# Pairwise field interactions with second operands held as quads of half-fields, and products folded before the reduction

**Trace summary.** One profiled execution on the slowest core, in us unless ns is written; L12 is line 12 of the kernel. 1 busy time (PEld: TensorE's weight loads), 2 busy tenths in 40 slices (PEclk: granted clock), 3 DMA queues, 4 the chain that ended last, 5 costly groups with the idle time before them and its releaser, 6 DMA issues.

```text
span 458.9 us, 9807 instructions
## 1 busy us (share of the span) xinstructions
PE 436.6 (95%) x4320; PEld 288.6 (63%) x4320; DVE 304.2 (66%) x291; ACT 35.5 (8%) x61; POOL 242.1 (53%) x260
## 2 busy tenths in 40 slices
PE   3977999999999999999999999999999999999997
PEld 1545566676667767676676666776767676764443
DVE  0046567787778787888787878888788788780000
ACT  1200010000010000000000000000000000001113
POOL 5777777777777777777777777777000000000000
PEclk9859899999999999999999999999999999999999
DMA  5226253444444443444444435444343233000000
GB/s 171 73 71 186 76 159 109 120 118 104 113 98 120 119 128 108 122 119 124 114 117 122 120 96 141 119 121 118 76 116 93 70 97 105 8 1 1 1 0 0
DMA packets 28670, 44.47 MB, mean 97 GB/s; under 512 B 6834, under 2 KB 7602, under 8 KB 28628
## 3 DMA queue, kind: packets, MB, share of 16 engines
q1 hardware_dynamic: 20436, 35.44, 25.9%
q0 software_dynamic: 8192, 8.40, 9.9%
HBM read 43.82 MB, written 0.00 MB: 95 GB/s over the span
## 4 chain that ended last, share of the span: by engine, by line
PE 85%; POOL 6%; DVE 4%; issue 3%; DMA 1%; ACT 0%; DVEq 0%
PE banks L644 48%; PE row_sums L569 25%; POOL gathered L367 6%; PE banks L593 6%; DVE products L480 3%; PE banks L604 3%; PE banks L548 3%; DMA gathered<-in_tbl,ids_sb 1%; DMA ids_sb<-in_ids 0%; PE banks L616 0%; ACT fields L413 0%; DVE products L486 0%; DVEq L202 0%; DVE fields L497 0%; DVEq L469 0%
## 5 line engine op out<-in xcount | busy, mean ns | idle before, releaser
L480 DVE TENSOR_TENSOR products<-banks,fields 128x1024 f32<-128x1024 f32 x232 | 269.2, 1216 | 73.1 <-PE banks L644 73.1
L367 POOL DMA_INDIRECT gathered<-in_tbl,ids_sb x256 | 241.9, 945 | 80.3 <-issue 76.2
L644 PE MATMUL banks<-fields,kernels 64*128 64x256 f32 x2048 | 250.8, 391 | 4.0 <-DVE products L480 3.0
L644 PEld LDWEIGHTS banks<-fields,kernels 64*128 64x128 f32 x2048 | 191.8, 189 | 60.1 <-issue 25.7
L569 PE MATMUL row_sums<-products,selector 128*32 128x256 f32 x1984 | 121.2, 385 | 0.0
L569 PEld LDWEIGHTS row_sums<-products,selector 128*32 128x32 f32 x1984 | 58.4, 110 | 52.1 <-issue 11.4
L382 ACT ACTIVATE fields<-banks 128x256 f32<-128x256 f32 (+1 forms) x28 | 18.4, 658 | 231.6 <-PE banks L548 231.5
L593 PE MATMUL banks<-sums,w_head 128*128 128x512 f32 x64 | 27.9, 594 | 0.0
L548 PE MATMUL banks<-identity_sb,gathered 128*128 128x128 f32 x128 | 20.6, 291 | 7.4 <-DMA gathered<-in_tbl,ids_sb 7.1
L548 PEld LDWEIGHTS banks<-identity_sb,gathered 128*128 128x128 f32 x128 | 14.0, 144 | 17.9 <-issue 13.8
L593 PEld LDWEIGHTS banks<-sums,w_head 128*128 128x128 f32 x64 | 12.1, 190 | 15.2 <-issue 15.2
(11 more groups left out here) (18 smaller groups left out, 19.8 us busy)
## 6 DMA issues: line engine op xcount, KB each, us to landing
kernels<-in_kernel_stream SPq DMA_DIRECT2D x128, 256.0 KB
gathered<-in_tbl,ids_sb POOLq DMA_INDIRECT x256, 2.7
fields<-in_w_top SPq DMA_DIRECT2D x1, 512.0 KB, 4.5
fields<-in_w_rows SPq DMA_DIRECT2D x1, 512.0 KB, 4.5
w_top_sb<-in_w_top SPq DMA_DIRECT2D x1, 512.0 KB
ids_sb<-in_ids SPq DMA_DIRECT2D x1, 128.0 KB, 2.0
identity_sb<-in_identity SPq DMA_DIRECT2D x1, 64.0 KB, 4.8
sums<-in_dense_t SPq DMA_DIRECT2D x4, 16.0 KB
```

The source lines that it names most:

```text
L367: nc.gpsimd.indirect_dma_start(gathered[:, GATHER_COLS // P * cell + t, EMB * odd:EMB * (odd + 1)], None, tables[field], bass.IndirectOffs ...
L480: nc.vector.tensor_tensor(made.rearrange("p (u c) w -> p u c w", c=2), inner[:, :, :, :], second.to_broadcast([P, 2, 2, width]), ALU.mult) ...
L644: last = matmul(bank_pair(FILL_OF_STEP[k])[:, chunk, width * i:width * (i + 1)], kernels[rows, load % KERNEL_SLOTS, at:at + P], fields[row ...
```

**Starting point.**

| what | value |
|---|---|
| median of 3 runs | 460.65 us (460.29 to 461.19) |
| profiled execution, time / span of its trace | 460.73 us / 458.9 us |
| TensorE matmuls busy | 436.6 us (95%) |
| VectorE busy | 304.2 us (66%) |
| GpSimd busy | 242.1 us (53%) |
| ScalarE busy | 35.5 us (8%) |
| chain that ended last | TensorE 85%, GpSimd 6%, VectorE 4% |
| mean granted TensorE clock | 0.981 of full |

**Task.**

```python
e = jnp.stack([tbl_f[ids[:, f]] for f in range(32)], axis=1)          # 1024 x 32 x 64
rows, cols = np.triu_indices(32, k=1)                                  # 496 pairs
p, q = e[:, rows, :], e[:, cols, :]
pij = jnp.einsum('bpe,dpe,bpd->bp', p, kernel, q)                      # kernel: 64 x 496 x 64
z = pij @ W.T + b                                                      # 256 wide
h = jnp.concatenate([z, dense_ctx], axis=1)                            # 272 wide
h = jnp.maximum(h @ W_top1 + b_top1, 0.0)                              # 512 wide
h = jnp.maximum(h @ W_top2 + b_top2, 0.0)                              # 256 wide
y = h @ W_top3
```

**Patch.** A step's second operand is now a quad, four fields of which each takes 32 partitions: even elements of the four embeddings in one tile, odd elements in another (`quads_sb`). The step's moving operands are the two fields of one pair, and the two weight blocks of a step give the even and the odd half of the outputs for all four second fields. So the products of the two halves have the same layout and may be added (folded) elementwise before the reduction over partitions. A folded group (two steps) is reduced by four column matmuls, an unfolded one by eight. Steps per piece go from 66 to 64 with the same number of interaction matmuls. Groups whose serial number is 98 or more (27 of quads, in the last piece) are folded by GpSimd behind its gathers, every fourth quad group of the second to fourth pieces before that (15 in all) by VectorE; the others, and pairs within a quad, are not folded. Reductions of folded groups come later (4 or 6 steps after the fill, not 3). In the first piece the quads are made by 28 extra transposes on TensorE with strided input and a second ScalarE copy; in the others, SyncE moves them out of `pairs_sb` by eight transfers of 64 KB per take (96 in all), and the takes stand some batches ahead of their first use. `row_sums` holds three row tiles in one bank and the fourth in the other. The head's first matmuls no longer wait for the bias vectors.

```diff
+QUADS = FIELDS // 4
+SPLIT = EMB // 2
 PAIR_ORDER = tuple(range(FPAIRS - 1, -1, -1))
-PIECES = ((0, 256), (256, 256), (512, 256), (768, 256))
-TILE_PAIRS = []
-for _at, _m in enumerate(PAIR_ORDER):
-    if _at % 4 == 3:
-        _a, _b, _c, _d = PAIR_ORDER[_at - 3:_at + 1]
-        TILE_PAIRS.append([("lone", _c, _d), ("lone", _a, _b)])
-    TILE_PAIRS += [[("full", _m, _n)] for _n in PAIR_ORDER[:_at]]
-GROUPS = len(TILE_PAIRS) // 2
-UNITS, GROUP_UNITS = [], []
-for _g in range(GROUPS):
-    GROUP_UNITS.append([])
-    for _q, _units in enumerate(sorted(TILE_PAIRS[2 * _g:2 * _g + 2], key=lambda units: (len(units), units[0][2]))):
-        for _i, _unit in enumerate(_units):
-            GROUP_UNITS[-1].append((len(UNITS), 2 * _q + _i))
-            UNITS.append(_unit)
-POSITIONS = 16
-ROW_TILES = -(-GROUPS // POSITIONS)
+QUAD_ORDER = tuple(range(QUADS - 1, -1, -1))
+QUAD_FIELDS = (2, 3, 0, 1)
+WIDTH = 256
+PIECES = BATCH // WIDTH
+TILES_A_PIECE = WIDTH // P
+QUAD_STEPS = [[("quad", _m, _q)] for _at, _m in enumerate(PAIR_ORDER) for _q in QUAD_ORDER[:_at // 2]]
+INNER_STEPS = []
+for _half in (QUAD_ORDER[0:4], QUAD_ORDER[4:8]):
+    for _two in (_half[1::-1], _half[3:1:-1]):
+        INNER_STEPS += [[(kind, 2 * q, 2 * q + 1) for q in _two] for kind in ("full", "lone")]
+GROUP_STEPS = 2
+QUAD_GROUPS = len(QUAD_STEPS) // GROUP_STEPS
+_quads = [("quads", k) for k in range(QUAD_GROUPS)]
+_inners = [("inners", k) for k in range(len(INNER_STEPS) // GROUP_STEPS)]
+GROUP_ORDER = _quads[:1] + _inners[:1] + _quads[1:6] + _inners[1:2] + _quads[6:26] + _inners[2:] + _quads[26:]
+GROUPS = len(GROUP_ORDER)
...
+POOL_FOLDS_FROM = 98
+FOLDED_BY = {}
+for _piece in range(PIECES):
+    for _g, (_kind, _k) in enumerate(GROUP_ORDER):
+        if _kind == "quads":
+            if GROUPS * _piece + _g >= POOL_FOLDS_FROM:
+                FOLDED_BY[_piece, _g] = "pool"
+            elif _piece > 0 and _k % 4 == 0:
+                FOLDED_BY[_piece, _g] = "dve"
+FOLDS = {engine: [group for group, by in FOLDED_BY.items() if by == engine] for engine in ("dve", "pool")}
+LAGS = {None: 3, "dve": 4, "pool": 6}
+BATCHES = [(piece, (g, g + 1)) for piece in range(PIECES) for g in range(0, GROUPS, 2)]
+BATCH_END = [GROUP_END[piece, groups[-1]] for piece, groups in BATCHES]
 REDUCE_AFTER = {}
-for _b, _end in enumerate(BATCH_END):
-    REDUCE_AFTER.setdefault(min(_end + LAG, len(STEPS) - 1), []).append(_b)
-CELL = 2 * HALF
-CELLS = 8
-CELL_OF_GROUP, CELL_FREE = {}, {}
-_next, _holder = 0, [-1] * CELLS
-for _piece, (_, _width) in enumerate(PIECES):
-    for _g in range(GROUPS):
-        _count = 4 * _width // CELL
-        _cells = range(_next, _next + _count)
-        CELL_OF_GROUP[_piece, _g] = _next
-        CELL_FREE[_piece, _g] = max(_holder[c] for c in _cells)
-        for _c in _cells:
-            _holder[_c] = BATCH_OF_GROUP[_piece, _g]
-        _next = (_next + _count) % CELLS
+_after = 0
+for _b, (_piece, _groups) in enumerate(BATCHES):
+    _after = max(_after, BATCH_END[_b] + max(LAGS[FOLDED_BY.get((_piece, g))] for g in _groups))
+    REDUCE_AFTER.setdefault(min(_after, len(STEPS) - 1), []).append(_b)
...
+GROUP_BUFFERS = 6
+GROUP_COLS = GROUP_STEPS * BANK_COLS
+def buffer_of(piece, g):
+    return (GROUPS * piece + g) % GROUP_BUFFERS
+def batch_that_frees(piece, g):
+    old = GROUPS * piece + g - GROUP_BUFFERS
+    return old // 2 if old >= 0 else None
...
+TAKE_LEAD = {1: (1, 0, 0, 0), 2: (3, 2, 1, 1), 3: (5, 2, 2, 1)}
 TAKES_BEFORE_STEP, TAKES_BEFORE_SUMS = {}, {}
 for _k, (_piece, _pairs) in enumerate(TAKES):
     _first = min(first_step(_piece, m) for m in _pairs)
-    if _piece == 0 and len(_pairs) == 1:
+    if _piece == 0:
         if _k > 0:
-            TAKES_BEFORE_STEP.setdefault(max(0, _first - 1), []).append(_k)
+            TAKES_BEFORE_STEP.setdefault(_first - (_k > 4), []).append(_k)
     else:
-        TAKES_BEFORE_SUMS.setdefault(max(k for k in REDUCE_AFTER if k < _first), []).append(_k)
+        _sums = [k for k in sorted(REDUCE_AFTER) if k < _first]
+        TAKES_BEFORE_SUMS.setdefault(_sums[-1 - TAKE_LEAD[_piece][_k % len(TAKE_LEAD[_piece])]], []).append(_k)
...
+QUADS_BEFORE_LOAD = {}
+for _k, (_piece, _pairs) in enumerate(TAKES):
+    if _piece > 0:
+        _load = next(load for load in range(KERNEL_SLOTS, LOADS)
+                     if FILL_OF_STEP[last_step_of_load(load - KERNEL_SLOTS)] > FILL_OF_TAKE[_k])
+        QUADS_BEFORE_LOAD.setdefault(_load, []).append(_k)
+QUADS_A_TAKE = BANK_COLS // WIDTH // 2
...
+        def quad_products(piece, g):
+            return products[:, buffer_of(piece, g), :].rearrange("p (d i c w) -> p d i c w", d=2, i=GROUP_STEPS, c=2)
+        def quad_tile(piece, g, part, block):
+            first = part * BANK_COLS + block * WIDTH
+            return products[:, buffer_of(piece, g), first:first + WIDTH]
+        def inner_products(piece, g, i, first, count):
+            at = i * BANK_COLS + first * WIDTH
+            return products[:, buffer_of(piece, g), at:at + count * WIDTH].rearrange("p (t w) -> p t w", w=WIDTH)
+        def both_parts(piece, g):
+            return [products[:, buffer_of(piece, g), BANK_COLS * part:BANK_COLS * (part + 1)] for part in range(2)]
+        def sums_bank(tile):
+            return row_sums[:, tile // (ROW_TILES - 1), 0:WIDTH]
...
+            def move_quads(k):
+                piece, pairs = TAKES[k]
+                home = piece % 2
+                quads = slice(pairs[0] // 2, pairs[-1] // 2 + 1)
+                if piece >= 2 and k == TAKE_OF_PAIR[piece, PAIR_ORDER[0]]:
+                    sp.wait_ge(product_ready, len(PIECE_STEPS) * (piece - 1))
+                sp.wait_ge(take_copied, k + 1)
+                for place, field in enumerate(QUAD_FIELDS):
+                    for part in range(2):
+                        first = EMB * (field % 2)
+                        sp.dma_start(quads_sb[SPLIT * place:SPLIT * (place + 1), home, quads, part, :],
+                                     pairs_sb[first + part:first + EMB:2, home,
+                                              pairs[0] + field // 2:pairs[-1] + 1:2, :]
+                                     ).then_inc(quads_moved[pairs[0] // 2 // QUADS_A_TAKE], 16)
             for load in range(KERNEL_SLOTS, LOADS):
+                for k in QUADS_BEFORE_LOAD.get(load, []):
+                    move_quads(k)
                 sp.wait_ge(filled, FILL_OF_STEP[last_step_of_load(load - KERNEL_SLOTS)] + 1)
                 load_kernels(load)
...
+            for piece, g in FOLDS["pool"]:
+                first, second = both_parts(piece, g)
+                pool.wait_ge(product_ready, GROUP_END[piece, g] + 1)
+                nc.gpsimd.tensor_tensor(first, first, second, ALU.add).then_inc(group_folded["pool"], 1)
...
+                nc.scalar.activation(pairs_sb[:, home, pairs[0]:pairs[-1] + 1, :],
+                                     flat_bank_pair(FILL_OF_TAKE[k])[:, 0:count * WIDTH].rearrange(
+                                         "p (m w) -> p m w", w=WIDTH), ACT.Copy).then_inc(take_copied, 1)
+                if piece == 0 and completes_quad(pairs):
+                    nc.scalar.activation(quads_sb[:, 0, pairs[0] // 2, :, :],
+                                         flat_bank_pair(FILL_OF_TAKE[k])[:, WIDTH:3 * WIDTH].rearrange(
+                                             "p (d w) -> p d w", w=WIDTH), ACT.Copy).then_inc(quad_taken, 1)
...
+            def fold(piece, g):
+                first, second = both_parts(piece, g)
+                dve.wait_ge(product_ready, GROUP_END[piece, g] + 1)
+                nc.vector.tensor_tensor(first, first, second, ALU.add).then_inc(group_folded["dve"], 1)
...
+                if kind == "quad":
+                    if piece == 0:
+                        dve.wait_ge(quad_taken, QUADS - n)
                     else:
-                        if n == last_n:
-                            second = fields[:, n:n + 1, cols].unsqueeze(2)
-                        else:
-                            second = fields[:, n:last_n + 1:last_n - n, cols].unsqueeze(2)
-                        nc.vector.tensor_tensor(made.rearrange("p (u c) w -> p u c w", c=2), inner[:, :, :, :],
-                                                second.to_broadcast([P, 2, 2, width]), ALU.mult
-                                                ).then_inc(product_ready, 1)
+                        dve.wait_ge(quads_moved[n // QUADS_A_TAKE], 16 * 8 * piece)
+                    second = quads_sb[:, home, n, :, :].unsqueeze(2)
+                    nc.vector.tensor_tensor(quad_products(piece, g)[:, :, i, :, :], inner[:, :, :, :],
+                                            second.to_broadcast([P, 2, 2, WIDTH]), ALU.mult
...
+                before = (piece, g - 1) if g > 0 else (piece - 1, GROUPS - 1)
+                if i == 0 and FOLDED_BY.get(before) == "dve":
+                    fold(*before)
...
+                    cell = GATHERS.index((piece, pairs[0])) % GATHER_CELLS
```

(173 more changed lines are left out.)

184 lines of the change are left out of this document (84 added, 100 removed).

**After the run.** Run time went down by 3.2%.

The changed kernel takes 444.97 us (median of four, 444.44 to 446.11) where the kernel before took 460.47 beside it: a ratio of 0.9678, with a 95% interval of 0.9647 to 0.9709. The profiled execution took 444.44 us, with a span of 442.6 us. The forecast of 449.0 us (442 to 457) holds the time; the gain is 15.5 us where 11.7 were forecast.

A forecast was written before the change was run, and what follows sets the result against it. The prediction took TensorE to bound the kernel in its long middle stretch. From 460.65 us it subtracted 19.7 us for folds and added 8 us of charges, giving 449.0 us, range 442 to 457.

The forecast's parts named there:

- GpSimd's 27 adds in the last piece: Last piece: 27 of the 42 folds, made on GpSimd, each saving 0.47 us of TensorE.
- the danger at 4 us an add: Last piece: 27 GpSimd adds from 322 us end near 430 us, bringing about 466 us; chance of slower 0.11.
- VectorE's 15 adds: Middle pieces and the last one's start: 15 of the 42 folds, each saving 0.47 us of TensorE.
- 8 us of charges: Costs set against the folds' saving: 3 for transposes, 4 for engine stalls, 1 for quad moves and bank waits.
- the 28 extra transposes in the first piece: First piece: 28 more transposes at 0.16 us, 4.5 us, part hidden while gathers bound the start; charged 3 us.
- VectorE and TensorE being level in the last piece: Last piece: four folded steps want 4.59 us of TensorE and 4.64 of VectorE, stalling each other; charged 4 us.
- SyncE's moves of the quads and bank waits: SyncE's quad moves and sharper bank waits between row tiles may cost 1 us.
- Folds were put at 19.7 us: TensorE's reductions: 42 folds at 0.47 us each save 19.7 us, all on the path that sets the end.

**Why the prediction held, and where its terms were off.**

- **The main cause: GpSimd's 27 adds in the last piece.** The prediction said that TensorE bounds the kernel and that every fold takes a set of four column matmuls off it. With these 27 folds as the only ones the kernel took 446.6 us, with none 458.0 us: 11.4 us, 0.42 us each. In the traces the last piece takes 90.4 us without folds and 80.3 with these 27 alone. Four steps with both their groups folded cost TensorE 4.66 us; unfolded they took 5.52.

- **The price of GpSimd's add.** No row before priced it; the prediction put the danger at 4 us an add. It takes 2.363 us. A group of two steps goes by in 4.66/2 = 2.33 us, so GpSimd is level with TensorE. The last add ends at 399.3 us, 3.7 us after the last fill and while the head's first matmuls run (395.5 to 409.5 us). The Trainium skill, page "GPSIMD Engine Reference", section "4.1 Engine selection", puts two-input elementwise work there at about twice VectorE's time; the trace agrees, 2363 against 1216 ns.

- **The step that was mis-sized on the gain side: VectorE's 15 adds.** They were counted at 0.47 us each like the others, 7.1 us. They brought 0.7 us beside no other folds and 1.6 us beside GpSimd's, within what the times can tell from nothing. An add stands in VectorE's queue ahead of the next products, which free TensorE's banks, and with the adds VectorE is busy 83 of the 93 us of such a piece. With the adds left out and the reduction still halved the kernel took 442.5 us against 445.0 with them, so they take back 2.5 us of what the shorter reduction gives. That shorter reduction was itself worth only 4.1 us (446.6 - 442.5). Its batches hold one folded group of two and are reduced a step later; in the chain the reduction falls by 0.43 us and the fills around it grow by 0.15, which leaves 0.28 us a fold.

- **The step that was mis-sized on the cost side: 8 us of charges.** Three were for the 28 extra transposes in the first piece; doubling them left the time as it was (445.04 against 444.97 us). Most of that work fills time in which TensorE waits for gathers; the second piece began 1.4 us later, and the last piece gave 1.1 us back, mostly because TensorE no longer waited 0.87 us for GpSimd's first add. Four were for VectorE and TensorE being level in the last piece, yet TensorE was busy 80.01 of its 80.9 us there; what fell short was the saving, since a folded batch is reduced in 1.00 us instead of half of 1.87. One was for SyncE's moves of the quads and bank waits; the whole quad form without any fold is 2.2 us faster than the kernel before (ratio 0.9952, interval 0.9929 to 0.9975). Fewer steps a piece, 64 for 66, may be the reason; that was not tried by itself.

- **So the sum was right partly by luck.** Folds were put at 19.7 us and brought 13.0 (457.96 - 444.97); everything else was put at a loss of 8 us, half of it a stall that belongs to the folds, and brought 2.5 (460.47 - 457.96; 2.2 by the ratio just given).

- **What the forecast passed over: the lead.** It called the quad moves' cost about 1 us with no word on where the takes (the transposes and copies that the moves start from) stand. With all takes at the last place before their first use the kernel took 465.1 us, 0.9% above the kernel before the change. The lead is worth 20 us, more than the whole gain.

**What to carry to other kernels.**

Price a fold by the engine that makes it: on an idle engine it is worth the whole saving, on one that frees the bottleneck's buffers much of it, here 2.5 of 4.1 us, comes back as a wait. Fold whole batches: one folded group of two brought 0.28 us, two brought 0.86. An operand that a DMA rearranges must be placed ahead by its copy, all its issues and its landing, or the stall (and the low clock behind it) eats more than the rearrangement saves. Extra work in a stretch where the bottleneck waits for transfers can be nearly free; doubling it is the way to see.

**What was not expected of the hardware.**

VectorE's adds, which read both operands from SBUF, slow GpSimd's issue of gathers. An indirect gather takes GpSimd 0.94 us; one that starts while such an add runs ends 0.81 to 0.89 us after the add does, at all 15 adds. The gather at 302.38 us, for instance, took 1.70 us beside the add from 302.05 to 303.26. In the timeline of the changed kernel:

```profile
...
302.05 1.22 DVE L527 TENSOR_TENSOR products<-products 128x1024 f32<-128x1024 f32 x1
...
302.38 1.70 POOL L432 DMA_INDIRECT gathered<-in_tbl,ids_sb  x1 [0.30 <-issue]
...
```

With VectorE's adds left out, GpSimd's own first add comes earlier:

```profile
...
322.71 2.37 POOL L439 TENSOR_TENSOR products<-products 128x1024 f32<-128x1024 f32 x1
```

The mean went from 945 to 970 ns, and with VectorE's adds left out it was 944 again. So the gathers ended at 329.1 us instead of 322.6 without VectorE's adds, GpSimd's first add began at 329.16 instead of 322.71, and TensorE waited 0.87 us for it; that is how folds in the second and third pieces lengthened the last. The page "SBUF — State Buffer" of the Trainium skill, section "Who interferes with whom", says that a VectorE instruction with two SBUF inputs contends with GpSimd's reads; the gather reads `ids_sb`, and the trace agrees. It also reports a probe in which such an operation did not stall the making of transfers; here the gathers beside the adds are longer, and the measurement decides. That a shared port is the cause is not shown by these runs.

VectorE's products, which read one operand from PSUM, were not slowed beside GpSimd's adds: 1215 ns from 334 to 392 us, 1216 over the whole kernel. The same section of the Trainium skill states that, outside the two-port modes, an instruction with at most one SBUF input does not contend, and the trace agrees: 1215 against 1216 ns.
